# A six-layer decoder on eight cores: reordering the steps of the mixer's head and one centring product

## The diff under test

On VectorE the two normalisations of the mixer stand behind the first and the second series step, each between two dependent steps, and `picked` stands between the second and the third doubling. The transposed tokens lie in two banks, and are copied and multiplied to `drive` tile by tile; `drive` has a bank of its own. The first filling of TensorE is 31 units of 128 columns for 36. The product of `centre` with the first 192 columns of `late` stands at the end of the mixer, in bank 1 and in place of a filling matmul, and ScalarE copies it there, ahead of the copies of the transposed `x`. GpSimd clears `ks["s0"]` behind the head masks of "x0" and not ahead of the mixer's deviation, and `negmax`, `centre`, `base` and `within` are in another order.

```diff
@@ gpsimd
             blank(flat(qs["s0"]).bitcast(F32))
-            blank(flat(ks["s0"]).bitcast(F32))
             mixer_deviation()
...
-            pool.memset(negmax[:, :, :, :], 0.0).then_inc(negmax_blank, 1)
             pool.wait_ge(powers_ready, 1)
...
-            pool.tensor_scalar(centre[:, :], col("ident"), -1.0 / D, None, ALU.add).then_inc(centre_ready, 1)
             pool.wait_ge(second_loaded, 16)
             pool.wait_ge(lag_own_ready, 1)
             pool.tensor_tensor(lag_wide[:, :, :], ...
-            mark(pool.tensor_tensor(base[:, :, :], x[:, :, :], base[:, :, :], ALU.add))
+            pool.tensor_scalar(centre[:, :], col("ident"), -1.0 / D, None, ALU.add).then_inc(centre_ready, 1)
+            pool.memset(negmax[:, :, :, :], 0.0).then_inc(negmax_blank, 1)
             pool.wait_ge(lag_row_ready, 1)
             pool.tensor_tensor(within[:, :, :], ...
+            mark(pool.tensor_tensor(base[:, :, :], x[:, :, :], base[:, :, :], ALU.add))
...
+            blank(flat(ks["s0"]).bitcast(F32))
             blank(vp["s0"][:, :])
@@ scalar
-            act.wait_ge(xT_filled.sem, xT_filled.at("m", T))
-            act.activation(xnT[:, :], bank(TB)[:, 0:S], ACT.Identity, bias=col("lnb"), scale=col("lng")).then_inc(xnT_ready, 1)
+            for t in range(T):
+                act.wait_ge(xT_filled.sem, xT_filled.at("m", t + 1))
+                act.activation(xnT[:, t * 128:t * 128 + 128], bank(XT[t])[:, 0:128], ACT.Identity, bias=col("lnb"), scale=col("lng")).then_inc(xnT_ready, 1)
...
+            act.wait_ge(weights_summed, 1)
+            act.copy(wself[:, 0:192], bank(1)[:, 0:192]).then_inc(weights_centred, 1)
             def transposed(L, dst):
...
-                    act.wait_ge(weights_summed, 3)
-                    act.copy(wself[:, 0:192], bank(TB)[:, 0:192]).then_inc(weights_centred, 1)
...
                 if L == "x0":
+                    act.wait_ge(weights_summed, 3)
                     act.copy(wself[:, 192:384], bank(QT[1])[:, 256:448]).then_inc(weights_centred, 1)
@@ vector
-            normalise("m", 1)
-            for c in SERIES[1:]:
+            for n, c in enumerate(SERIES[1:]):
                 settle()
                 mark(dve.scalar_tensor_tensor(series[:, :], series[:, :], c, r, ALU.add, ALU.mult))
+                if n < T:
+                    normalise_tile("m", 1, n)
...
             for have in (1, 2, 4):
-                settle()
+                dve.wait_ge(dve_step, powers_at if have == 4 else done[0])
...
+                if have == 2:
+                    powers_at = done[0]
+                    dve.wait_ge(wdrive_ready, 2)
+                    dve.wait_ge(mixer_blank, 3)
+                    dve.wait_ge(drive_filled, T)
+                    dve.wait_ge(second_loaded, 16)
+                    mark(dve.scalar_tensor_tensor(picked[:, :, :], bank(DRIVE)[:, 0:256].rearrange("p (k r) -> p k r", r=R), bdrive[:, :],
+                                                  col("pick").unsqueeze(1).broadcast_to([128, K8, R]), ALU.add, ALU.mult))
+                    picked_at = done[0]
-            dve.wait_ge(wdrive_ready, 2)
...
-            settle()
+            dve.wait_ge(dve_step, picked_at)
             mark(dve.tensor_reduce(chunk[:, :], picked[:, :, :], AX.X, ALU.add))
@@ tensor
-                    to = bank(XT[t])[:, 0:128] if before else bank(TB)[:, t * 128:t * 128 + 128]
+                    to = bank(XT[t])[:, 0:128]
...
-            keep_busy(36)
+            keep_busy(31)
...
-            pe.wait_ge(xnT_ready, 1)
             pe.wait_ge(wdrive_ready, 2)
-            pe.matmul(bank(TB)[:, 256:512], wdrive[:, :], xnT[:, :], start=True, stop=True).then_inc(drive_filled, 1)
+            for t in range(T):
+                pe.wait_ge(xnT_ready, t + 1)
+                pe.matmul(bank(DRIVE)[:, t * 128:t * 128 + 128], wdrive[:, :], xnT[:, t * 128:t * 128 + 128], start=True, stop=True).then_inc(drive_filled, 1)
...
-            keep_busy(4, 1)
+            pe.wait_ge(late_loaded, 16)
+            pe.matmul(bank(1)[:, 0:192], centre[:, :], late[:, 0:192], start=True, stop=True).then_inc(weights_summed, 1)
...
-                    pe.wait_ge(centre_ready, 1)
-                    pe.wait_ge(late_loaded, 16)
-                    pe.matmul(bank(TB)[:, 0:192], centre[:, :], late[:, 0:192], start=True, stop=True).then_inc(weights_summed, 1)
                     pe.wait_ge(gains_in, 1)
...
+                if L == "x0":
+                    pe.wait_ge(weights_centred, 1)
                 pe.wait_ge(kallb_ready.sem, kallb_ready.at(L, 1))
```

More of the change, by code:

```diff
@@ L397, in decoder @@
         YB = (5, 6)
-        INJ, LAG, YC, Q0C = 1, 7, 4, 2
+        INJ, LAG, YC, Q0C, DRIVE = 1, 7, 4, 2, 3
         OUT = (0, 3)
@@ L809, in moments, with normalise_tile @@
                     dve.tensor_scalar(veps[:, t:t + 1], mv[:, t, 1:2], scale, eps, ALU.mult, ALU.add).then_inc(stats_ready.sem, 1)
+            def normalise_tile(L, kind, t):
+                dve.wait_ge(rstd_ready.sem, rstd_ready.at(L, t + 1 if L == "f" else 1))
+                dve.tensor_scalar(xn[:, t, :], x[:, t, :], mv[:, t, 0:1], rstd[:, kind, t:t + 1],
+                                  ALU.subtract, ALU.mult).then_inc(xn_ready.sem, 1)
             def normalise(L, kind):
                 for t in range(T):
-                    dve.wait_ge(rstd_ready.sem, rstd_ready.at(L, t + 1 if L == "f" else 1))
-                    dve.tensor_scalar(xn[:, t, :], x[:, t, :], mv[:, t, 0:1], rstd[:, kind, t:t + 1],
-                                      ALU.subtract, ALU.mult).then_inc(xn_ready.sem, 1)
+                    normalise_tile(L, kind, t)
             def add_result(L):
```

## The program it belongs to

```python
def _L0_attn_ref(x, ...):                      # the mixer; x comes in already layer-normalised
    residual = x
    xn = (x - mu) / jnp.sqrt(var + 1e-05) * ln_g + ln_b
    x_proj, z = jnp.split(xn @ W_in.T + b_in, 2, axis=-1)
    z = jax.nn.silu(z)
    dt = jnp.clip(jnp.exp(log_dt), 0.0001, 1.0)
    A_bar = jnp.clip(jnp.exp(-jnp.exp(A_log) * dt[:, None]), 1e-08, 1.0 - 1e-08)
    B_proj = x_proj @ W_B.T * dt.mean()
    A_mean = jnp.exp(t_idx[:, None, None] * jnp.log(A_bar)[None]).mean(axis=1)
    x_mean = ...                               # causal convolution of B_proj with A_mean, 16 states
    y = (x_mean @ W_C.T + D_skip * x_proj) * z
    return y @ W_out.T + b_out + residual

x = x + _L0_attn_ref(_layernorm(x), ...)       # mixer, "m"
x = x + _L0_xattn_ref(_layernorm(x), ctx, ctx, ...)   # cross attention, "x0"
x = x + _L0_ffn_ref(_layernorm(x), ...)        # latent attention and 8 experts, "s0"
x = x + _L1_attn_ref(_layernorm(x), ...)       # "s1"
x = x + _L1_xattn_ref(_layernorm(x), ctx, ctx, ...)   # "x1"
x = x + _L1_ffn_ref(_layernorm(x), ...)        # "f"
```

## The kernel as it stood

| | |
|---|---|
| time, median of 3 runs (113.63 to 113.75) | 113.72 us |
| profiled execution, its own time | 113.76 us |
| span of its slowest core (cores: 111.3 to 112.0) | 112.0 us |
| busy TensorE / VectorE / ScalarE / GpSimd | 97.0 / 68.6 / 62.8 / 40.3 us |
| chain that ended last: TensorE / VectorE / ScalarE / GpSimd | 66 / 18 / 8 / 1 % |

### Its profile

The page is one execution under the profiler, slowest core; times in us unless marked ns, Lnnn a source line. Parts: engine busy times, 40 slices in busy tenths (PEclk is TensorE's granted clock), DMA queues, the critical chain, the costliest instruction groups (busy, mean ns, idle before and its releaser), DMA issues.

```text
span 112.0 us, 2228 instructions; the slowest of 8 cores (111.3 to 112.0 us)
## 1 busy us (share of the span) xinstructions
PE 97.0 (87%) x799; PEld 61.0 (55%) x808; DVE 68.6 (61%) x215; ACT 62.8 (56%) x156; POOL 40.3 (36%) x81
## 2 busy tenths in 40 slices
PE   5997998888768999999999989579999889789991
PEld 2574864435433244568999975424444456435590
DVE  0789475746699994244394287699961646736311
ACT  4146165442477977964663864877879022482170
POOL 7899489999326800003733005000000023000600
PEclk9999999999999999999999999999999999999999
DMA  3999999500000000000000000000000000000001
GB/s 84 154 175 251 392 342 314 189 4 0 0 9 0 0 0 0 6 0 0 0 0 0 6 0 3 0 0 0 0 6 0 0 0 0 6 0 0 0 0 47
DMA packets 2314, 5.56 MB, mean 50 GB/s; under 512 B 384, under 2 KB 1152, under 8 KB 2048
## 3 DMA queue, kind: packets, MB, share of 16 engines
q1 hardware_dynamic: 2160, 5.42, 17.4%
q10 hardware_dynamic: 144, 0.01, 0.1%
HBM read 5.30 MB, written 0.13 MB: 48 GB/s over the span
## 4 chain that ended last, share of the span: by engine, by line
PE 66%; DVE 18%; ACT 8%; issue 4%; POOL 1%; DVEq 0%; another core or an unknown queue 0%; ACTq 0%; POOLq 0%
PE psum L1468 8%; PE psum L1155 7%; PE psum L1455 7%; PE psum L1577 6%; PE psum L1589 6%; DVE qs_s L1041 4%; PE psum L1417 3%; ACT P L648 3%; DVE negmax L955 2%; PE psum L1627 2%; PE psum L1261 2%; PE psum L1641 2%; PE psum L1323 2%; PE psum L1477 1%; PE psum L1301 1%
## 5 line engine op out<-in xcount | busy, mean ns | idle before, releaser
L458 POOL TENSOR_TENSOR rstd<-veps,minus_half 128x1 f32<-128x1 f32 x10 | 5.4, 555 | 41.3 <-DVE veps L809 41.3
L720 ACT ACTIVATE P<-psum 128x512 f32<-128x512 f32 x32 | 17.6, 602 | 4.2 <-PE psum L1455 3.8
L1155 PE MATMUL psum<-busy 128*128 128x512 bf16 (+1 forms) x53 | 13.9, 372 | 1.4 <-POOL busy L486 1.3
L1047 DVE TENSOR_REDUCE qs_s<-psum 128x4 bf16<-128x1024 f32 x12 | 14.3, 1225 | 0.2 <-PE psum L1417 0.2
L1417 PE MATMUL psum<-kz_s,QA_s 128*128 128x512 bf16 x30 | 9.5, 381 | 1.7 <-ACT kz_s L667 0.5
L1455 PE MATMUL psum<-QM_s,kz_s 128*128 128x256 bf16 (+1 forms) x64 | 10.7, 274 | 0.3 <-ACT P L720 0.2
L1155 PEld LDWEIGHTS psum<-busy 128*128 128x128 bf16 x59 | 6.3, 114 | 5.9 <-issue 2.3
L1468 PE MATMUL psum<-P,vp_s 128*32 128x256 f32 x128 | 9.4, 388 | 0.0
L757 ACT ACTIVATE hid<-psum,later 128x256 f32<-128x256 f32 x16 | 6.7, 472 | 4.4 <-PE psum L1577 4.4
L1455 PEld LDWEIGHTS psum<-QM_s,kz_s 128*128 128x128 bf16 (+1 forms) x64 | 4.9, 97 | 6.7 <-DVE QM_s L1034 1.6
L1589 PE MATMUL psum<-w,hid 128*128 128x128 f32 x64 | 8.3, 276 | 0.0
(11 more groups left out here) (281 smaller groups left out, 202.7 us busy)
## 6 DMA issues: line engine op xcount, KB each, us to landing
w<-expert_w SPq DMA_DIRECT2D x2, 1024.0 KB, 12.1
fw<-mlp_w SPq DMA_DIRECT2D x2, 256.0 KB, 13.0
later<-weights_later SPq DMA_DIRECT2D x1, 487.0 KB, 10.8
mid<-weights_mid SPq DMA_DIRECT2D x1, 457.0 KB, 7.2
later_rows<-bias_rows_later SPq DMA_DIRECT2D x1, 456.0 KB, 10.0
late<-weights_late SPq DMA_DIRECT2D x1, 385.5 KB, 9.2
rows<-bias_rows SPq DMA_DIRECT2D x1, 256.0 KB, 7.8
early<-weights_early SPq DMA_DIRECT2D x1, 192.0 KB, 2.8
```

Source lines behind the costliest of these rows:

```text
L458: pool.tensor_tensor(rstd[:, kind, t:t + 1], veps[:, t:t + 1], minus_half[:, 0, 0:1], ALU.pow).then_inc(rstd_ready.sem, 1)
L720: act.activation(P[:, h:h + 2, kc, :], bank(at).rearrange("p (h s) -> p h s", h=2), ACT.Exp, scale=A["scale"]).then_inc(p_ready.sem, 1)
L1047: dve.tensor_reduce(qs[L][:, h:h + QH, 0], psum[:, 2 * t:2 * t + 2, :].rearrange("p b (h c) -> p (b h) c", c=S), AX.X, ALU.max, negate=Tru ...
L1155: pe.matmul(bank(to)[:, 0:width], busy[:, 0:128], busy[:, 0:width], start=True, stop=True)
```

## Expected

The head was taken as bound by TensorE, waiting for normalised tokens, then ScalarE; GpSimd's clearing would limit the gain at "s0" to 0.4 - 0.1 = 0.3 us. Sum: 113.72 - 0.33 = 113.39 us, range 113.0 to 113.75.

## Measured

Change in run time: +1.7%.

| | before | after |
|---|---|---|
| time, median of 4 runs | 113.67 us (113.44 to 113.75) | 116.16 us (114.67 to 116.55) |
| ratio, 95% interval | | 1.017 (1.0131 to 1.0210) |
| profiled execution, its own time | 113.76 us | 116.12 us |
| span of its slowest core | 112.0 us | 114.3 us |
| median span of its cores | 111.65 us | 111.35 us |

A forecast was written before the change was run, and what follows sets the result against it.

The forecast's parts named there:

- The gain of the head: Mixer's head: tokens ready 0.2 to 0.3 us earlier, series 0.45, xz products near 8.3 us, everything to new x about 0.4.
- Five filling units less let TensorE follow.: Mixer's head: copying and multiplying by tile and five filling units less let TensorE follow the earlier tokens; no separate size.
- The way to a slower kernel: TensorE, less filling and a gap between tiles: full clock later, xz 1.72 us for 0.86, 114.25 us; slower 0.10.
- 0.25 us from the copy of wself, given back by GpSimd: Cross attention: copy (0.32 us) leaves the path, another 0.25 us; GpSimd's moved clearing holds the power of "s0" to 0.3.

## Review

### Why the prediction was wrong

The main cause of the slower time is the one line that looked like a saving: the first filling of TensorE, matmuls of a constant, cut from 36 units of 128 columns to 31. With 31 units 26 of 96 cores were long, that is above 112.6 us; with 36 units it was 17 of 314, and the kernel before with nothing but this cut took 115.37 us against 113.98. All eight long cores that were traced, over all kernels, took the step from 1.2 to 2.4 GHz only within the xz products or behind them, which lasted 1.39 to 1.71 us on them for 0.86; that is at some 9.5 us or later, where with 31 or 36 units the other traced cores had taken it by 7.2. Such a core pays about 1.7 us, and the time is that of the slowest of eight: at 27 per cent a core, a run is free of one in 0.73^8 = 8 per cent of cases (none of the 12 runs with 31 units was), at 5 per cent in 0.95^8 = 66 per cent (25 of the 40 with 36 units were). The rest of the slowdown is a second loss, in cross attention. With filling set there the changed kernel took 115.19 us in place of 116.16, and with the five units put back alone 113.67 (beside these two the kernel before took 113.98, beside the 116.16 it took 113.67).

- *The gain of the head (tokens ready 0.2 to 0.3 us earlier, the series 0.45, everything up to the new x 0.4).* Right in its total on the cores that step in time: by medians over cores the new x started 0.34 us earlier. The terms were not as sized: on the cores compared (core 2 of either kernel) the tokens came only 0.1 to 0.2 us earlier, GpSimd's power 0.17 for 0.25, and the series 0.64. With the filling put back to 36 the changed kernel took 113.47 to 113.75 us in the four runs of six without a long core, the kernel before 113.84 to 114.08 in six of nine: medians 113.59 and 113.91, 0.3 us gained, the size that was forecast. (The forecast works out 0.3 and subtracts 0.33.)
- *"Five filling units less let TensorE follow."* This is the step that failed. The filling was priced as work in the way of the products, not as what brings the clock up, and the sum has no term for the clock. The rows of before could have warned. On core 2 the filling of 512 columns took twice as long at 6.72 us as at 8.72, so that core was at 1.2 GHz until about 7.2 us, and the products that follow were next to pay; chain that ended last, before:

```profile
6.72 0.45 PE psum L1155
...
8.72 0.22 PE psum L1155
```

- *The way to a slower kernel (the full clock comes later, xz takes 1.72 us for 0.86, 114.25 us, chance 0.10).* The mechanism was named; its size and its odds were off. xz took 1.64 us on a long core, near what was named, but the products and the filling ahead of it lost as much again, so that the late step cost 1.7 us. The time was worked out for one core and not for the slowest of eight, the gap between the two tiles was not needed (the kernel before with the shorter filling has no such split, and 8 of 32 cores were long), and a second loss was not seen at all.
- *The second loss.* On 6 of the 32 cores of the changed kernel the mean granted clock was 0.985. On the two that were traced it fell to 0.50 at about 20 us for 3.4 us, 1.4 us lost. With filling of 0.32 us set where the moved product had stood in cross attention, none of 32 cores had it. Over all kernels a mean of about 0.985 was found on 17 of 230 cores where the product had gone and no filling replaced it, and on 5 of 330 where product or filling stood. So it is more frequent where the product has gone; but these kernels differ in their first filling too, and with 36 units it was 1 of 48 with and without that filling. All three traced falls followed a late step, yet five other traced cores were late without a fall, and with 44 units six of 78 cores had the lower mean without a late step. What brings the fall stays open, and so does where the clock was low on the untraced cores.
- *0.25 us from the copy of wself, given back by GpSimd.* There was nothing to give back. From the new x to the score products the time moved by 0.02 us (start of x 14.97 to 14.42, of the score products 18.82 to 18.25, core 2 of either kernel). TensorE now waits 0.24 us for the context values (vx) where the moved product had stood. The copy, 17.94 to 18.26 us before, had stood beside the transposes of the queries, which the next copy (qTb) needs too: qTb started 0.36 us behind the start of these transposes before, and 0.37 behind it after (17.26 and 17.63 us). GpSimd did become the chain up to the power of "s0", as said, and cost 0.05 us at most (x moved by 0.55, the power by 0.50). Timeline, before and then after:

```profile
17.84 0.44 PE L1281 MATMUL psum<-early,qrow 128*128 128x128 f32 x2
...
18.20 0.43 ACT L639 CAST qTb<-psum 128x128 bf16<-128x128 f32 x2
```

```profile
16.46 0.56 PE L1276 MATMUL psum<-late,centre 128*128 128x192 f32 x2 [0.24 <-DVE vx_x L842]
```

That the schedule alone does not decide a late step is shown by two cores of one execution, of the kernel before with the shorter filling. Their TensorE rows agree to 0.03 us up to 6.7 us; one has the full rate from there on, the other is still at the lower one at 9.45 us. The Trainium skill says, in "TensorE: Matmul & The Clock Gate", Part 1 ("What's actually happening"), that the monitor behind the clock runs free of the kernel's start, so that the point of the step depends on where in the monitor's cycle the first matmul falls. The traces agree: in the execution of the kernel before, the first matmul started at 1.30 us on every core, and one core stepped near 7.2 us and another within its first filling, which took 3.41 us for 4.02.

### What to carry to other kernels

Filling ahead of the first real matmuls is not idle work to be trimmed by the time it takes: count how often a core steps late with it and without, over many cores and runs, because a loss that meets one core in four meets nearly every run when the slowest of eight is timed. Read the spans of all cores before the slowest core's page, and where a product moves off TensorE's stretch, ask what it did there for the clock.

### What the runs showed of the hardware

- The level before the first step is not in the granted clock of the profile: it read 1.00 while 512 columns took 0.43 us. Durations show it.
- The clock can fall to 0.50 behind a stretch where TensorE was busy by the records for 66 to 100 per cent of each microsecond (core 3 of the changed kernel, 16 to 20 us) and its longest gap was 0.34 us. Core 0 of the same execution ran the same products with the same gaps and kept its clock.
- A longer first filling trades one loss for another: with 44 units no core of 78 was above 113.1 us, but the runs without a fall took 114.28 to 114.68 us, against 113.59 us, the median of the runs without a long core with 36 (those on another chip, on which the kernel before differed by 0.1 us).
